# Threshold of a top-k found by two bits a round: three candidates counted at once, in thirteen rounds

**Trace summary.** How to read it: one execution, slowest core, us unless ns; L and a number is a source line. 1 busy time by engine, 2 the same in 40 slices (tenths; PEclk the granted TensorE clock), 3 DMA queues, 4 the chain that set the end, 5 groups by cost and what they waited for, 6 DMA issues and landing times.

```text
span 1156.7 us, 27142 instructions
## 1 busy us (share of the span) xinstructions
PE 1115.6 (96%) x11816; PEld 520.3 (45%) x11816; DVE 817.9 (71%) x1172; ACT 681.1 (59%) x1258; POOL 191.8 (17%) x146
## 2 busy tenths in 40 slices
PE   7999989999999999999999999999999999999998
PEld 6743456666666533333343333334333334433333
DVE  7489743444333888888887888888788888788802
ACT  4765431111111377777766777776677776577794
POOL 3623833444422200010000010000001000001000
PEclk8999999999999999999999999999999999999999
DMA  7844795778431102323122350330505303011001
GB/s 235 211 141 150 220 224 170 169 169 169 115 96 18 21 3 56 47 48 58 26 33 34 61 93 12 47 58 2 92 3 93 52 7 57 2 39 39 2 3 37
DMA packets 69223, 90.04 MB, mean 78 GB/s; under 512 B 9776, under 2 KB 52272, under 8 KB 69104
## 3 DMA queue, kind: packets, MB, share of 16 engines
q1 hardware_dynamic: 61728, 75.38, 29.3%
q0 software_dynamic: 7376, 12.92, 5.0%
HBM read 58.36 MB, written 29.52 MB: 76 GB/s over the span
## 4 chain that ended last, share of the span: by engine, by line
PE 83%; DVE 8%; DMA 2%; ACT 2%; POOL 2%; SPq 1%; issue 1%; ACTq 0%; DVEq 0%; POOLq 0%
PE PS L1368 36%; PE PS L1497 18%; PE PS L1474 8%; PE PS L1453 8%; DVE marks L1028 5%; PE PS L1256 2%; PE PS L1424 2%; PE PS L1389 2%; POOL arena L517 1%; PE PS L1238 1%; PE PS L1441 1%; DMA qk<-arena 1%; ACT expP L802 1%; PE PS L1159 1%; PE PS L1393 1%
## 5 line engine op out<-in xcount | busy, mean ns | idle before, releaser
L1028 DVE TENSOR_REDUCE marks<-PS 128x1 f32<-128x1024 f32 x512 | 604.5, 1219 | 157.5 <-PE PS L1441 87.9
L802 ACT ACTIVATE expP<-PS 128x512 f32<-128x512 f32 x1024 | 531.8, 604 | 222.0 <-PE PS L1368 221.8
L1368 PE MATMUL PS<-arena 96*32 96x512 bf16 (+1 forms) x4096 | 290.9, 380 | 9.3 <-DVE marks L1028 7.3
L1368 PE MATMUL PS<-qkbuf 99*32 99x512 bf16 (+1 forms) x3784 | 271.4, 380 | 7.1 <-DVE marks L1028 5.5
L1497 PE MATMUL PS<-expP,Vg 128*17 128x512 f32 x2048 | 264.6, 592 | 1.9 <-ACT arena L786 1.1
L1368 PEld LDWEIGHTS PS<-arena 96*32 96x32 bf16 (+1 forms) x4096 | 103.2, 95 | 209.4 <-issue 51.1
L1368 PEld LDWEIGHTS PS<-qkbuf 99*32 99x32 bf16 (+1 forms) x3784 | 94.9, 95 | 184.0 <-ACT expP L802 40.0
L775 ACT ACTIVATE arena<-PS,arena 128x512 f32<-128x512 f32 x64 | 43.8, 687 | 181.5 <-PE PS L1453 181.5
L1453 PE MATMUL PS<-arena,expP 128*128 128x512 f32 x256 | 119.5, 592 | 3.3 <-ACT arena L775 3.0
L1474 PE MATMUL PS<-expP,arena 128*128 128x256 f32 x512 | 114.9, 379 | 0.0
L555 POOL COPY Vg<-V 128x544 f32<-128x544 f32 x16 | 10.8, 714 | 607.0 <-PE PS L1497 607.0
(11 more groups left out here) (187 smaller groups left out, 682.3 us busy)
## 6 DMA issues: line engine op xcount, KB each, us to landing
expP<-fc SPq DMA_DIRECT2D x16, 1024.0 KB, 7.4
qkbuf<-qk SPq DMA_DIRECT2D x96, 128.0 KB, 5.2
arena<-qk SPq DMA_DIRECT2D x96, 128.0 KB, 5.5
qk<-arena SPq DMA_DIRECT2D x14, 384.0 KB, 3.6
qk<-arena SPq DMA_DIRECT2D x14, 336.0 KB, 3.0
qkbuf<-x SPq DMA_DIRECT2D x8, 512.0 KB, 8.2
table<-qkbuf POOLq DMA_DIRECT2D x8, 512.0 KB, 7.5
acc<-expP SPq DMA_DIRECT2D x8, 512.0 KB, 3.1
```

The costliest lines, as they stand in the source:

```text
L802: nc.scalar.activation(expP[:, p % RING * PAIRS_KT + i // G4, i % G4, :], PS[:, score_bank(g, tile, last), :], ACT.Exp, scale=SCALE).then_ ...
L1028: return nc.vector.tensor_reduce(nmax[:, which, n], PS[:, bank:bank + 2, :].rearrange("p b k -> p (b k)"), AX.X, ALU.max, negate=True)
L1368: ins = mm(PS[part, bank, :], rows[:, at + part.start:at + part.stop], moving, start=True, stop=True)
```

**Old kernel.**

| | us |
|---|---|
| time, median of 3 executions | 1159.24 (1157.92 to 1160.91) |
| time of the profiled execution | 1158.73 |
| its span | 1156.7 |
| PE busy | 1115.6 (96%) |
| DVE busy | 817.9 (71%) |
| ACT busy | 681.1 (59%) |
| POOL busy | 191.8 (17%) |
| first and last count matmul start at | 44.0 and 93.4 |

**Computes.**

```python
x  = L0_attn_x                                   # (4, 1024, 256)
xn = _layernorm(x)
# experts: xf is xn as (4096, 256)
scores = (jnp.tanh(xf @ gate_w.T) + 1.0) * 0.5   # (4096, 8)
vals, idx = jax.lax.top_k(scores.T, k)           # k = 4096 // 8 = 512 per expert
kept_w, flat_idx = vals.T, idx.T.reshape(-1)
y = _layernorm(xf[flat_idx].reshape(k, n, d), ln_gamma, ln_beta)
h = gelu(jnp.einsum('knd,nfd->knf', y, fc1s) + b1s)
o = (jnp.einsum('knf,ndf->knd', h, fc2s) + b2s) * kept_w[:, :, None]
ffn = xf.at[flat_idx].add(o.reshape(k * n, d))
return x + attention(xn) + ffn
```

**Modification.** Every round now tries three candidates, which part the interval in four, and adds the number that pass, times the step, to the threshold. So 13 rounds yield the 26 bits. The count operation runs three times a round, with outputs in three buffers of marks; the matmul over partitions has three columns in place of one. The operations that halved the steps on the chip are gone (the step is a constant of the program). Between two counts TensorE has twice the other work: four value tiles, and from round 7 two half thirds; VectorE has one remainder in each of rounds 7 to 12, where it had one in every second round from 14 to 24. The later sums use other columns of the same PSUM bank.

```diff
+        more_marks = sb("more_marks", [P, 2, RUN], BF16)
+        marks_of = [marks[:, :], more_marks[:, 0, :], more_marks[:, 1, :]]
...
             def count_over():
-                nc.vector.tensor_scalar(marks[:, :], scores[:, :], cand[:, :], None, ALU.is_ge, ALU.add,
-                                        accum_out=cnt[:, :]).then_inc(s["cnt_ready"], 1)
+                for j in range(3):
+                    last = nc.vector.tensor_scalar(marks_of[j], scores[:, :], cands[:, j:j + 1], None, ALU.is_ge, ALU.add,
+                                                   accum_out=cnt[:, j:j + 1])
+                last.then_inc(s["cnt_ready"], 1)
 
             def probe_next(n):
 
+
+                step = 0.5 ** (2 * n - 1)
                 dve.wait_ge(s["cnt_sum"], n)
-                chain(nc.vector.tensor_scalar(gain[:, :], PS[:, 2, 0:1], float(KEEP), step[:, :], ALU.is_ge, ALU.mult))
-                if n < BISECT:
-                    chain(nc.vector.tensor_scalar(cand[:, :], thr[:, :], gain[:, :], nstep[:, :], ALU.add, ALU.add))
+                chain(nc.vector.tensor_scalar(passed[:, :], PS[:, 2, 0:3], float(KEEP), None, ALU.is_ge, ALU.add, accum_out=gain[:, :]))
+                chain(nc.vector.tensor_scalar(thr[:, :], gain[:, :], step, thr[:, :], ALU.mult, ALU.add))
+                if n < BISECT // 2:
+                    for j in range(3):
+                        last = nc.vector.tensor_scalar(cands[:, j:j + 1], thr[:, :], step / 4 * (j + 1), None, ALU.add)
+                    chain(last)
                     count_over()
-                nc.vector.tensor_scalar(thr[:, :], thr[:, :], gain[:, :], None, ALU.add)
-                nc.vector.tensor_scalar(step[:, :], step[:, :], 0.5, None, ALU.mult)
-                chain(nc.vector.tensor_scalar(nstep[:, :], nstep[:, :], 0.5, None, ALU.mult))
...
-            for n in range(1, BISECT + 1):
+            for n in range(1, BISECT // 2 + 1):
                 probe_next(n)
-                if FIRST_THIRD + 2 <= n < BISECT and (n - FIRST_THIRD) % 2 == 0:
-                    remainders((n - FIRST_THIRD - 2) // 2)
-                if n == FIRST_THIRD + 1:
+                if FIRST_THIRD // 2 + 1 <= n < BISECT // 2:
+                    remainders(n - FIRST_THIRD // 2 - 1)
+                if n == FIRST_THIRD // 2:
...
-                mm(PS[:, 2, 0:1], same_b[:, :], cnt[:, :], start=True, stop=True).then_inc(s["cnt_sum"], 1)
+                mm(PS[:, 2, 0:3], same_b[:, :], cnt[:, :], start=True, stop=True).then_inc(s["cnt_sum"], 1)
...
-            for n in range(1, BISECT + 1):
+            for n in range(1, BISECT // 2 + 1):
                 count(n)
-                if n < FIRST_THIRD:
-                    for tile in range(2):
-                        value_tile(8 + 2 * n + tile)
-                    if n == FIRST_THIRD - 1:
-                        fold_value_bias()
-                else:
-                    half_third(n - FIRST_THIRD)
+                for tile in range(4):
+                    if 4 * n + 6 + tile < NT:
+                        value_tile(4 * n + 6 + tile)
+                if n == FIRST_THIRD // 2:
+                    fold_value_bias()
+                    half_third(0)
+                if n > FIRST_THIRD // 2:
+                    half_third(2 * (n - FIRST_THIRD // 2) - 1)
+                    half_third(2 * (n - FIRST_THIRD // 2))
             half_third(15)
```

More of the change, by code:

```diff
@@ L181, in program @@
         thr = sb("thr", [P, 1])
-        step = sb("step", [P, 1])
-        nstep = sb("nstep", [P, 1])
-        cand = sb("cand", [P, 1])
+        cands = sb("cands", [P, 3])
+        passed = sb("passed", [P, 3])
         gain = sb("gain", [P, 1])
-        cnt = sb("cnt", [P, 1], BF16)
+        cnt = sb("cnt", [P, 3], BF16)
         same_b = sb("same_b", [P, P], BF16)
@@ L819, in _ @@
             nc.vector.memset(thr[:, :], 0.0)
-            nc.vector.memset(step[:, :], 1.0)
-            nc.vector.memset(nstep[:, :], 0.5)
-            chain(nc.vector.memset(cand[:, :], 1.0))
+            for j in range(3):
+                last = nc.vector.memset(cands[:, j:j + 1], 0.5 * (j + 1))
+            chain(last)
             def statistics(c):
@@ L957, in _ @@
             dve.wait_ge(s["sums_done"], 1)
-            chain(nc.vector.tensor_scalar(small[:, 2:3], PS[:, 2, 1:2], -1.0, float(KEEP), ALU.mult, ALU.add))
-            chain(nc.vector.tensor_tensor(out=small[:, 3:4], in0=small[:, 2:3], in1=PS[:, 2, 2:3], op=ALU.subtract))
+            chain(nc.vector.tensor_scalar(small[:, 2:3], PS[:, 2, 4:5], -1.0, float(KEEP), ALU.mult, ALU.add))
+            chain(nc.vector.tensor_tensor(out=small[:, 3:4], in0=small[:, 2:3], in1=PS[:, 2, 5:6], op=ALU.subtract))
             chain(nc.vector.scalar_tensor_tensor(out=taken, in0=rank, scalar=small[:, 3:4], in1=eq, op0=ALU.is_le, op1=ALU.mult))
@@ L966, in _ @@
             dve.wait_ge(s["sums_done"], 2)
-            chain(nc.vector.tensor_scalar(rank, rank, PS[:, 2, 3:4], -1025.0, ALU.add, ALU.add))
+            chain(nc.vector.tensor_scalar(rank, rank, PS[:, 2, 6:7], -1025.0, ALU.add, ALU.add))
             nc.vector.tensor_tensor(out=pos, in0=rank, in1=gt, op=ALU.mult).then_inc(s["pos_ready"], 1)
@@ L1303, in _ @@
             turn_scores()
-            for n in range(1, BISECT + 1):
+            for n in range(1, BISECT // 2 + 1):
                 count(n)
-                if n < FIRST_THIRD:
-                    for tile in range(2):
-                        value_tile(8 + 2 * n + tile)
-                    if n == FIRST_THIRD - 1:
-                        fold_value_bias()
-                else:
-                    half_third(n - FIRST_THIRD)
+                for tile in range(4):
[7 more added lines that the diff above has]
+                    half_third(2 * (n - FIRST_THIRD // 2))
             half_third(15)
             pe.wait_ge(s["sum_ready"], 1)
-            mm(PS[:, 2, 1:2], same, small[:, 0:1], start=True, stop=True)
-            mm(PS[:, 2, 2:3], before, small[:, 1:2], start=True, stop=True).then_inc(s["sums_done"], 1)
+            mm(PS[:, 2, 4:5], same, small[:, 0:1], start=True, stop=True)
+            mm(PS[:, 2, 5:6], before, small[:, 1:2], start=True, stop=True).then_inc(s["sums_done"], 1)
             half_third(16)
             pe.wait_ge(s["sum_ready"], 2)
-            mm(PS[:, 2, 3:4], before, small[:, 4:5], start=True, stop=True).then_inc(s["sums_done"], 1)
+            mm(PS[:, 2, 6:7], before, small[:, 4:5], start=True, stop=True).then_inc(s["sums_done"], 1)
             half_third(17)
```

**Effect.** About level: a run takes 0.29% more time than it did.

The changed kernel takes 1161.85 us (median of 20 runs) where the kernel before takes 1158.48 in the same comparison: ratio 1.0029, 95% interval 1.0022 to 1.0035, so 3.4 us slower. Its profiled execution took 1163.25 us with a span of 1161.1; that of before, 1158.73 and 1156.7. A second comparison gave 1.0037 (1.0024 to 1.0051), with a profile of span 1159.0.

The account below looks back on a forecast made before the run. TensorE was taken to bound the bisection; its lead of some 3.5 us there shrinks to about 2 through the store loop, and later work moves along: 1159.2 - 2.0 = 1157.2 us, range 1155.2 to 1160.2.

Parts of the forecast that it names:

- TensorE bounds the stretch and the round trips were hidden: Bisection's 26 rounds: TensorE busy 22.97 of 23.00 us up to 67 us, so halving rounds saves at most 5.0 us.
- VectorE gives little back within the rounds: Bisection rounds: three counts cost VectorE 1.44 us for 0.96; with a remainder 3.7 us a round against TensorE's 3.6.
- the loop through ScalarE, GpSimd and the store caps the lead: High parts of thirds 4 and 6, waiting for stores, stand 8.49 us apart, which the change doesn't shorten.
- this loop would start 1.7 us sooner: High part of third 2, which waited for TensorE until 77.00 us, comes 1.7 us sooner; third 6's near 92.3.
- the forecast lead of 2 us: End of the bisection: TensorE comes some 3.5 us earlier, but the store loop lets only about 2 through.
- What follows, token list, gather, experts, hangs on these two and should move with them: Behind the bisection: these stages move with VectorE's remainder of third 6 and TensorE's third 8, about 2 us sooner.
- The way to slower that had been named: Three counts delay parts and loop by 1 us or so; a transfer lands later in experts: about 1162.8 us, chance 0.03.

**Why the prediction was wrong.**

The kernel became 3.4 us slower (1161.85 us) where 2.0 us less had been forecast (1157.2), and the main cause is this: GpSimd's low parts of thirds 5 and 6 now run back to back, from 96.92 to 101.31 us, just when VectorE makes the token list, and VectorE's operations wait until they end. Two operations that alone take 0.48 and 0.42 us took 1.64 and 2.23; TensorE waited 2.2 us for the second and came to the transposes of the positions at 105.64 us in place of 103.20. With those low parts, and that of third 7, cut to 8 of 512 columns the kernel took 0.9997 of the time before, 3.7 us less than the changed kernel. The collision is seen best in the time from TensorE's start of third 8 to the transposes: 5.80 us in the kernel before, 8.19 in the changed kernel, and 5.47 with the low parts cut, though TensorE's clock had fallen at the first count in both of the last two.

With only the order of two ScalarE operations changed (the middle part of third 5 ahead of the high part of third 6), and all work kept, the kernel took 3.1 us less than the changed kernel in the same comparison. That supports the collision but is not clean evidence of its size: in the profiles the stretch from third 8 to the transposes shrank from 9.66 to 7.13 us, 0.8 of it because TensorE waited less for VectorE and 1.65 because the clock, which had fallen behind that wait in the changed kernel, did not fall.

TensorE's idle time ahead of the first count, with the fall of the clock that may follow, is the smaller cause. The four kernels side by side, by the start of the transposes in one profile each and by their time (before: 103.20 us and 1); the first idle time was filled with two value tiles that otherwise come behind the first count:

| | first idle time as changed | first idle time filled |
|---|---|---|
| low parts whole | 105.64 us; 1.0029 | 103.26 us; 1.0018 |
| low parts of thirds 5 to 7 cut | 103.11 us; 0.9997 | 100.32 us; 0.9983 |

Down the columns the cut low parts are worth 2.5 and 2.9 us at the transposes, and 3.7 and 4.1 us of the time (0.0032 and 0.0035 of 1158.5). Along the rows the first idle time with its fall is worth 2.4 and 2.8 us at the transposes, but only 1.3 and 1.6 us of the time.

- That TensorE bounds the stretch and the round trips were hidden: right. The last count started 2.5 us sooner in the first profile of the changed kernel and 3.9 in a second (90.83 and 89.52 for 93.37), where some 5 were forecast as the most and 3.5 as likely for the end of the bisection.
- That VectorE gives little back within the rounds: too cautious. A count kept its 0.48 us, but a round with its remainder, put at 3.7 us, kept up with TensorE's 3.54 us (two of the old rounds with one remainder took 4.04), and VectorE was busy for 21.06 us from 67 to 93.5 us where it had been for 24.21. The three counts are not what costs.
- That the loop through ScalarE, GpSimd and the store caps the lead: right in kind. The high parts of thirds 4 and 6, which wait for stores, still stood 8.5 us apart.
- That this loop would start 1.7 us sooner: mis-sized. The high part of third 2 came at 77.62 us in one profile of the changed kernel and 76.35 in another, for 77.00 before: 0.6 us later, and 0.65 sooner. The wait that the new order puts ahead of the first count was left out: TensorE stands idle until three counts are made, 1.93 us for 1.13. In the profile with the later high part the clock fell behind it, another 1.7 us. So TensorE began third 8 at 97.45 and 96.14 us, for 97.40 before, where the forecast lead of 2 us would have put it at 95.4.
- "What follows, token list, gather, experts, hangs on these two and should move with them": this is the step that failed, and it turns a small gain into a loss. The durations of the token list were taken as they stood, but some of them are lengths of a wait for GpSimd, and that wait changes with the timing. TensorE has no count and no wait between thirds 6 and 7 any more, so third 7 is done sooner against ScalarE's store loop. ScalarE's high part of third 7 no longer waits for it (0.92 us before), the middle part of third 6 behind it comes sooner, and the gap between the low parts of thirds 5 and 6, in which one of VectorE's operations had run at full speed, closes. The sign was there to be read before: the first operation already took 0.84 us where its like took 0.42, and ended 0.3 us behind GpSimd's.
- The way to slower that had been named, three counts ahead of every remainder that delay the parts, and a transfer that lands later in the experts, gave 1162.8 us. That this is near the measured time is luck: with the three counts all in place and only the low parts cut, the loss was gone.

The Trainium skill, SBUF — State Buffer, section "Who interferes with whom", says that GpSimd and VectorE share one pair of ports, that whoever issues first holds it for its whole instruction while the other is fully blocked, and that VectorE needs it with two inputs from SBUF or in a two-port mode, which `tensor_scalar` can enter but not in the form that writes an accumulator. The traces agree: operations with two SBUF inputs took 1.64 and 2.23 us for 0.48 and 0.42, a scan 2.59 for 0.69, the `tensor_scalar` on integers 1.88 for 0.29, and a count, which writes an accumulator, took its 0.48 from 77.51 us on under a GpSimd operation (76.22 to 78.35).

The rest is the clock. Of the changed kernel's runs 18 had a mean granted clock of 0.993 or 0.994 and one 0.996; of 32 runs of the kernel before, 4 had 0.994 and the others 0.995 or more; of 12 runs of the kernel before with its first idle time made as long as in the changed kernel, 7 had 0.994. But where the changed kernel had only its ScalarE order changed, with the first idle time as it was, 1 of 12 had 0.994. The mean does not count falls either. Every profile has a stretch at 0.50 between 13 and 24 us, 10.2 us long in that of the kernel before and 6.8 in the first of the changed kernel, and this difference weighs as much as one later fall: the kernel before and the one with its first idle time made longer both show 0.996, the second with a fall at 141 us.

One fall takes 1.7 us from the matmuls behind it, but what it costs depends on its place. At 45 us (first count), at 101 (behind the wait for the token list) or at 155 (experts) it delayed what followed; at 141 us it cost nothing, as TensorE's wait for ScalarE at 151.5 us shrank by as much (1.43 and 1.03 us in two profiles, for 3.03 before). The changed kernel had falls at 45 and 155 us in one execution and at 101 in another.

How much of the 3.4 us is clock and how much is collision can't be split exactly, since the collision also makes an idle time behind which the clock can fall. With the low parts cut all eleven runs still had a mean of 0.994, so the 3.7 us did not come from a better mean clock; 2.5 of them show at the transposes. The rest may have come because a fall moved from 155 us, where it costs, to 141, where it doesn't; two profiles are too few to show it. Why filling the first idle time gives 2.4 us at the transposes and only 1.3 of the time stays open.

With it filled and the low parts cut as well, the kernel took 0.9983 of the time before, 2.0 us less, just the gain that had been forecast. That does not bear the forecast out: this kernel leaves out low parts, which had held up VectorE in the kernel before too, and the kernel before with the same low parts cut was not run.

The Trainium skill, TensorE: Matmul & The Clock Gate, section "What's actually happening", has the clock halved for a TensorE that was idle. The level agrees (0.50). But the same 1.93 us of idle time was followed by a fall in one profile of the changed kernel and not in the other, and 1.94 us in the kernel before with two spare counts ahead of the first by none there.

**What to carry to other kernels.**

When work on one engine is brought forward, look at what GpSimd runs beside VectorE in the stretch behind it, and treat every VectorE duration there that is longer than its like as a wait that will move. Before a short stretch of critical small operations, either keep GpSimd's SBUF work off it by the order of what feeds it (here one exchange on ScalarE was worth 3.1 us, part of it through the clock) or count on their ending with GpSimd's. Price a fall of the clock by where it comes: ahead of a longer wait it can be free. And when an iterative search is made coarser, count the first round, which has nothing to hide behind.

**What the runs showed of the hardware that was not expected.**

- A VectorE scan with two SBUF inputs was held by a GpSimd operation of 2.13 us for nearly all of its length: 0.69 us became 2.55 and 2.59. The GpSimd operation had started only 0.11 us ahead of the scan in one case and 0.09 in the other. It goes the other way too: a GpSimd operation that began during such a scan (99.42 us, scan from 99.19 to 99.88, in the kernel before) took 2.40 us for 2.13.
- TensorE's clock fell to half after 1.93 us without matmuls in one execution and not in the next of the same kernel; it also held at 1.00 after 3.03 us in the kernel before. What the engine idled in a given place does not tell whether the clock falls there.
- A fall at 141 us, behind 2.4 us without matmuls, made eight matmuls take 5.02 us for 3.60 and cost nothing by 151.5 us.
- A matmul with three columns in place of one cost the same 169 ns.
